# Twelve attention and gated-FFN units on eight cores: one PSUM bank for each half's scores and mix, and a new order of the engines

**Profile.** One profiled execution on the slowest core, in us unless ns is written; L12 is line 12 of the kernel. 1 busy time (PEld: TensorE's weight loads), 2 busy tenths in 40 slices (PEclk: granted clock), 3 DMA queues, 4 the chain that ended last, 5 costly groups with the idle time before them and its releaser, 6 DMA issues.

```text
span 271.2 us, 7671 instructions; the slowest of 8 cores (270.1 to 271.2 us)
## 1 busy us (share of the span) xinstructions
PE 253.7 (94%) x2646; PEld 176.7 (65%) x2646; DVE 231.4 (85%) x585; ACT 192.5 (71%) x354; POOL 162.9 (60%) x182
## 2 busy tenths in 40 slices
PE   8979899998999999999999999999999999998785
PEld 8735676576676577576667667567567567566564
DVE  5798988998998998998998998998998998897624
ACT  6758578588588588588578578678678677678532
POOL 6779393586386387387387377378378377457000
PEclk9999999999999999999999999999999999999999
DMA  6944625805624714723824634823733712303200
GB/s 151 281 147 109 163 84 127 193 17 126 148 80 98 191 49 112 172 69 86 180 73 99 162 92 93 167 75 79 174 101 82 201 56 69 89 4 74 66 10 12
DMA packets 18039, 29.58 MB, mean 109 GB/s; under 512 B 3024, under 2 KB 5328, under 8 KB 18000
## 3 DMA queue, kind: packets, MB, share of 16 engines
q1 hardware_dynamic: 17712, 28.95, 43.1%
q10 hardware_dynamic: 288, 0.13, 0.2%
HBM read 17.14 MB, written 0.13 MB: 64 GB/s over the span
## 4 chain that ended last, share of the span: by engine, by line
PE 58%; DVE 12%; issue 6%; ACT 5%; POOL 3%; ACTq 0%; DVEq 0%; POOLq 0%
PE proj L1324 21%; PE turn L1310 12%; PE mix L1403 8%; PE ffn L1425 7%; PE score L1371 4%; PE score L1358 2%; ACT gate L636 2%; DVE gate L951 2%; POOL rcos L436 1%; DVE hT L977 1%; POOL qkr L443 1%; DVE root L816 1%; DVE peak L879 1%; PE stats L1434 1%; ACT L630 1%
## 5 line engine op out<-in xcount | busy, mean ns | idle before, releaser
L1324 PE MATMUL proj<-wqkv,x_attn 128*128 128x512 f32 x144 | 76.7, 617 | 2.0 <-ACT sq L560 0.5
L436 POOL TENSOR_TENSOR rcos<-rcos,rsin 128x512 f32<-128x512 f32 x24 | 30.5, 1272 | 27.6 <-DVE rsin L857 21.3
L452 POOL TENSOR_TENSOR rsin<-q_raw,tables 128x512 f32<-128x512 f32 x24 | 30.5, 1271 | 22.3 <-ACT q_raw L567 22.3
L459 POOL TENSOR_TENSOR rcos<-rcos,rsin 128x512 f32<-128x512 f32 x24 | 30.5, 1272 | 14.3 <-DVE root_h L820 11.3
L560 ACT ACTIVATE sq<-proj 128x512 f32<-128x512 f32 x48 | 28.2, 599 | 11.4 <-PE proj L1324 6.8
L848 DVE TENSOR_TENSOR rcos<-proj,tables 128x512 f32<-128x512 f32 x48 | 33.0, 688 | 3.6 <-ACT sq L560 2.1
L1310 PE MATMUL turn<-ident,qkr 128*128 128x128 f32 x192 | 30.1, 280 | 2.1 <-POOL qkr L443 0.9
L834 DVE TENSOR_REDUCE ssum<-sq 128x16 f32<-128x1024 f32 x24 | 29.2, 1217 | 3.0 <-ACT sq L560 2.7
L466 POOL TENSOR_TENSOR qkr<-rcos,rnorm 128x512 f32<-128x512 f32 x24 | 25.0, 1043 | 10.5 <-issue 8.4
L1403 PEld LDWEIGHTS mix<-v,pT 128*32 128x32 f32 x768 | 19.8, 109 | 17.5 <-ACT pT L610 10.3
L443 POOL TENSOR_TENSOR qkr<-rcos,rnorm 128x512 f32<-128x512 f32 x24 | 25.0, 1042 | 10.1 <-issue 7.4
(11 more groups left out here) (118 smaller groups left out, 482.9 us busy)
## 6 DMA issues: line engine op xcount, KB each, us to landing
wqkv<-in_Wqkv_dram SPq DMA_DIRECT2D x36, 256.0 KB, 5.2
v<-vn SPq DMA_DIRECT2D x72, 128.0 KB, 2.4
wo<-in_Wo_dram SPq DMA_DIRECT2D x12, 256.0 KB, 5.2
v<-vn SPq DMA_DIRECT2D x36, 64.0 KB, 2.0
w<-in_W_dram SPq DMA_DIRECT2D x6, 342.0 KB, 5.7
w<-in_W_dram SPq DMA_DIRECT2D x6, 192.0 KB, 6.0
rotary<-in_rotary_dram SPq DMA_DIRECT2D x2, 160.0 KB, 6.5
rotary<-in_rotary_dram SPq DMA_DIRECT2D x2, 128.0 KB, 4.8
```

The costliest lines, as they stand in the source:

```text
L436: nc.gpsimd.tensor_tensor(rcos[:, h, K], rcos[:, h, K], rsin[:, h, K], ALU.add).then_inc(k_added[h], 1)
L452: nc.gpsimd.tensor_tensor(halves(rsin[:, h, Q]), halves(q_raw[:, h])[:, :, ::-1, :], rotary_table(u, Q, 1), ALU.mult).then_inc(q_rotated_s ...
L459: nc.gpsimd.tensor_tensor(rcos[:, h, Q], rcos[:, h, Q], rsin[:, h, Q], ALU.add).then_inc(q_added[h], 1)
L1324: nc.tensor.matmul(proj_bank[h if i == V else i][:, :], x_attn[:, tokens(u)], wqkv[:, layer(u) % 2, h, i], start=True, stop=True).then_inc ...
```

**Old kernel.**

- time, median of 3: 274.61 us (273.79 to 274.83)
- the profiled execution's own time: 273.13 us
- its span, slowest core (all cores 270.1 to 271.2): 271.2 us
- TensorE matmul busy: 253.7 us (94%)
- VectorE busy: 231.4 us (85%)
- ScalarE busy: 192.5 us (71%)
- GpSimd busy: 162.9 us (60%)
- granted TensorE clock: 1.00 on all cores

**Reference program.**

```python
x = x + first_attn(layernorm(x)) + layers(layernorm(x))
def layers(x):                                   # six times
    x = attn_layer(shift_tokens(x), Wqkv[i], q_scale[i], k_scale[i], Wo[i]) + x
    x = ffn_layer(shift_tokens(x), ln_g[i], ln_b[i], W1[i], b1[i], W2[i], b2[i]) + x
def attn_layer(x, ...):                          # 16 heads of 64
    q, k, v = split(x @ Wqkv)
    q = rotary(l2norm(q) * qs);  k = rotary(l2norm(k) * ksc)
    sim = q @ k.T * 8, masked to the own window of 32 tokens and the one before
    return (softmax(sim) @ v) @ Wo
def ffn_layer(x, ...):
    a, gate = split((layernorm(x) * g + bln) @ W1 + b1)
    return a * gelu(gate) @ W2 + b2
```

**Change tried.** The scores and the mix of half 0 both go to `score_bank`, those of half 1 both to `mix_bank`. The mask of half 0 waits for the normalised mix of half 0 of the unit before; that of half 1 waits for the layer norm's spread root, which stays in `mix_bank`. `mix` has no wait for its bank any more. In the first attention, `v0` moves to `mix_bank`, and its scores and turned probabilities to `stat_bank`. The lists of all engines are written anew, and in several steps the order of two waits is swapped.

```diff
+        half_bank = [score_bank, mix_bank]
 def mask(u, h):
-    wait_chunk_before(pe, shifted, u, h)
+    if h == 0:
+        wait_unit_before(pe, normed[0], u)
+    else:
+        wait_unit_before(pe, spread_ready, u)
+        if u == 0:
+            pe.wait_ge(v0_ready, 1)
-    nc.tensor.matmul(score_bank[:, :], ident16[:, :], ...
+    nc.tensor.matmul(half_bank[h][:, :], ident16[:, :], ...
 def mix(u, h):
-    wait_chunk_before(pe, normed, u, h)
-    if h == 0:
-        at_least(pe, spread_ready, u)
-    last = nc.tensor.matmul(mix_bank[rows, ...
+    last = nc.tensor.matmul(half_bank[h][rows, ...
```

The repeated step of TensorE, in the order after; marks show what moved against the list before (there the step began at `narrow(s-2, 1)`):

```diff
 mix(s-2, 0)
-mask(s-1, 0)
 turn_probs(s-2, 1)
 project(s-1, 1, K)
 mix(s-2, 1)
 turn_mixed(s-2, 0)
 project(s-1, 1, Q)
 turn_mixed(s-2, 1)
 project_out(s-2, 0)
 project_out(s-2, 1)
 project(s-1, 0, V)
-turn_keys(s-1, 0)
 centre(s-2)
-project(s-1, 1, V)
+mask(s-1, 0)
+turn_keys(s-1, 0)
 variance(s-2)
+project(s-1, 1, V)
 widen_gates(s-2)
-turn_queries(s-1, 0)
 spread_root(s-2)
+turn_queries(s-1, 0)
 widen_values(s-2)
 score(s-1, 0)
 turn_queries(s-1, 1)
 narrow(s-2, 0)
 narrow(s-2, 1)
 narrow(s-2, 2)
+mask(s-1, 1)
 turn_keys(s-1, 1)
-mask(s-1, 1)
-project(s, 0, K)
 turn_probs(s-1, 0)
+project(s, 0, K)
 score(s-1, 1)
 project(s, 0, Q)
```

The repeated step of GpSimd, first before, then after:

```diff
-rotate_queries(s-1, 0)
-add_queries(s-1, 0)
-norm_keys(s-1, 0)
-rotate_queries(s-1, 1)
-add_queries(s-1, 1)
-norm_queries(s-1, 0)
-inverse_root(s-2)
-norm_queries(s-1, 1)
-add_keys(s-1, 1)
-norm_keys(s-1, 1)
-layer_tables(s-1)
-add_keys(s, 0)
+add_queries(s-1, 1)
+add_keys(s-1, 1)
+norm_queries(s-1, 1)
+norm_keys(s-1, 1)
+layer_tables(s-1)
+rotate_queries(s, 0)
+add_queries(s, 0)
+add_keys(s, 0)
+norm_keys(s, 0)
+norm_queries(s, 0)
+rotate_queries(s, 1)
+inverse_root(s-1)
```

ScalarE copies `key_out(s, 0)` after `value_out(s, 0)`; VectorE takes `reciprocals(s-1, 0)` and `rotate_sin(s, 0)` ahead of `rotate_cos(s, 0, K)`, and `rotate_cos(s, 0, Q)` right behind `sum_squares(s, 0)`. In the last unit, cut to the core:

```diff
 # ScalarE
-gelu(10, 2)
-query_out(11, 1)
-load_table(10, ACT.Exp)
-key_out(11, 1)
-numerators(11, 0)
-probs_out(11, 0)
-numerators(11, 1)
+query_out(11, 1)
+gelu(10, 2)
+key_out(11, 1)
+load_table(10, ACT.Exp)
+numerators(11, 0)
+numerators(11, 1)
+probs_out(11, 0)
 # TensorE: score(11, 0), score(11, 1), turn_probs 0 and 1, mix 0 and 1 in a row,
 # narrow(10, 0..2) moved behind turn_mixed(11, 0)
 # VectorE
+peaks(11, 0)
+below_peak(11, 0)
+peaks(11, 1)
+below_peak(11, 1)
 scale_values(10)
```

More of the change, by code:

```diff
@@ L492, in _ @@
             norm_queries(0, 0)
[L493 to L516, removed]
+            for s in range(1, 11):
                 add_queries(s - 1, 1)
-                norm_queries(s - 1, 0)
-                inverse_root(s - 2)
+                add_keys(s - 1, 1)
                 norm_queries(s - 1, 1)
-                add_keys(s - 1, 1)
                 norm_keys(s - 1, 1)
                 layer_tables(s - 1)
+                rotate_queries(s, 0)
+                add_queries(s, 0)
                 add_keys(s, 0)
[L526 to L529, removed]
+                norm_keys(s, 0)
+                norm_queries(s, 0)
+                rotate_queries(s, 1)
+                inverse_root(s - 1)
             add_queries(10, 1)
-            norm_queries(10, 0)
-            inverse_root(9)
+            add_keys(10, 1)
             norm_queries(10, 1)
-            add_keys(10, 1)
             norm_keys(10, 1)
@@ L538, in _ @@
             add_queries(11, 0)
+            add_keys(11, 1)
+            norm_keys(11, 0)
             rotate_queries(11, 1)
+            norm_queries(11, 0)
             add_queries(11, 1)
[L541 to L542 removed]
             inverse_root(10)
             norm_queries(11, 1)
[L545 removed]
             norm_keys(11, 1)
@@ L695, in _ @@
             query_out(0, 0)
+            first_exp()
+            square(1, 0, Q)
             square(1, 0, K)
-            square(1, 0, Q)
-            first_exp()
             query_out(0, 1)
@@ L701, in _ @@
             key_out(0, 1)
-            copy_queries(1, 0)
+            first_probs_out()
             probs_out(0, 0)
[L704 to L724, removed]
+            for s in range(2, 12):
+                numerators(s - 2, 1)
+                copy_queries(s - 1, 0)
+                probs_out(s - 2, 1)
+                mixed_out(s - 2, 0)
+                square(s - 1, 1, Q)
+                mixed_out(s - 2, 1)
+                copy_queries(s - 1, 1)
+                square(s - 1, 1, K)
+                load_table(s - 2, ACT.Gelu)
+                square_centred(s - 2)
+                value_out(s - 1, 0)
+                key_out(s - 1, 0)
+                value_out(s - 1, 1)
+                query_out(s - 1, 0)
+                gelu(s - 2, 0)
+                gelu(s - 2, 1)
+                gelu(s - 2, 2)
+                load_table(s - 2, ACT.Exp)
+                query_out(s - 1, 1)
                 numerators(s - 1, 0)
@@ L830, in sum_squares @@
                 if live(u):
-                    for i in (K, Q):
+                    for i in (Q, K):
                         dve.wait_ge(squared[i][h], u + 1)
@@ L1086, in _ @@
             sum_squares(1, 0)
+            peaks(0, 1)
+            inverse_norms(1, 0, (0,))
+            below_peak(0, 1)
             denominators(0, 0)
-            rotate_cos(1, 0, Q)
-            peaks(0, 1)
-            reciprocals(0, 0)
-            below_peak(0, 1)
-            normalise(0, 0)
-            inverse_norms(1, 0, (0,))
-            rotate_sin(1, 1)
-            inverse_norms(1, 0, (1, 2))
-            denominators(0, 1)
-            first_added()
-            inverse_norms(1, 0, (3, 4))
-            reciprocals(0, 1)
-            inverse_norms(1, 0, (5, 6))
-            rotate_cos(1, 1, K)
-            normalise(0, 1)
-            inverse_norms(1, 0, (7,))
+            inverse_norms(1, 0, (1,))
+            reciprocals(0, 0)
+            first_added()
+            normalise(0, 0)
+            inverse_norms(1, 0, (2,))
+            denominators(0, 1)
+            rotate_cos(1, 0, Q)
+            reciprocals(0, 1)
+            inverse_norms(1, 0, (3, 4, 5))
+            normalise(0, 1)
+            rotate_cos(1, 1, K)
+            rotate_sin(1, 1)
+            inverse_norms(1, 0, (6, 7))
             rotate_cos(1, 1, Q)
+            add_attention(0)
             sum_squares(1, 1)
-            add_attention(0)
-            inverse_norms(1, 1, (0,))
             scale_channels(0)
             variance_eps(0)
-            inverse_norms(1, 1, (1, 2, 3, 4))
+            inverse_norms(1, 1, (0, 1, 2, 3, 4, 5, 6, 7))
             add_folded(0, 1)
-            inverse_norms(1, 1, (5,))
             spread_out(0)
-            inverse_norms(1, 1, (6,))
             scale_gates(0)
-            inverse_norms(1, 1, (7,))
             scale_values(0)
@@ L1120, in _ @@
             gated(0, 1)
+            peaks(1, 0)
             gated(0, 2)
-            peaks(1, 0)
             below_peak(1, 0)
@@ L1125, in _ @@
             denominators(1, 0)
-            reciprocals(1, 0)
+            rotate_sin(2, 0)
             rotate_cos(2, 0, K)
-            rotate_sin(2, 0)
             peaks(1, 1)
             below_peak(1, 1)
+            reciprocals(1, 0)
             sum_squares(2, 0)
+            rotate_cos(2, 0, Q)
+            inverse_norms(2, 0, (0,))
             normalise(1, 0)
             denominators(1, 1)
-            inverse_norms(2, 0, (0, 1))
+            inverse_norms(2, 0, (1,))
             reciprocals(1, 1)
-            inverse_norms(2, 0, (2,))
-            rotate_cos(2, 0, Q)
-            inverse_norms(2, 0, (3,))
+            inverse_norms(2, 0, (2, 3))
             normalise(1, 1)
+            inverse_norms(2, 0, (4,))
             rotate_cos(2, 1, K)
-            inverse_norms(2, 0, (4, 5, 6, 7))
+            inverse_norms(2, 0, (5,))
             rotate_sin(2, 1)
+            inverse_norms(2, 0, (6, 7))
             rotate_cos(2, 1, Q)
@@ L1145, in _ @@
             sum_squares(2, 1)
-            inverse_norms(2, 1, (0,))
             scale_channels(1)
             variance_eps(1)
-            inverse_norms(2, 1, (1, 2, 3, 4, 5, 6, 7))
+            inverse_norms(2, 1, (0, 1, 2, 3, 4, 5, 6))
             spread_out(1)
             add_folded(1, 1)
-            for s in range(3, 10):
+            for s in range(3, 11):
+                inverse_norms(s - 1, 1, (7,))
                 scale_gates(s - 2)
@@ L1169, in _ @@
                 sum_squares(s, 0)
+                rotate_cos(s, 0, Q)
+                inverse_norms(s, 0, (0,))
                 normalise(s - 1, 0)
+                inverse_norms(s, 0, (1,))
                 denominators(s - 1, 1)
-                inverse_norms(s, 0, (0, 1))
+                inverse_norms(s, 0, (2,))
                 reciprocals(s - 1, 1)
-                inverse_norms(s, 0, (2,))
-                rotate_cos(s, 0, Q)
                 inverse_norms(s, 0, (3,))
                 normalise(s - 1, 1)
+                inverse_norms(s, 0, (4,))
+                rotate_sin(s, 1)
+                inverse_norms(s, 0, (5, 6))
                 rotate_cos(s, 1, K)
-                inverse_norms(s, 0, (4, 5, 6, 7))
-                rotate_sin(s, 1)
+                inverse_norms(s, 0, (7,))
```

(171 more changed lines are left out.)

241 lines of the change are left out of this document (41 added, 200 removed).

**Estimate beforehand.** TensorE was taken to bound the steady part, but not the tail. From 274.61 us, 2 for the units and 2 for the tail gave 270.6, set to 271.3 for caution; 8 times in 10 between 267.8 and 275.6.

**After the run.** Slower: a run takes 14.4% more time than it did.

The changed kernel takes 314.28 us (median of 4, 311.90 to 314.91) against 274.72 us; the ratio is 1.1437, with an interval of 1.1358 to 1.1516. The forecast was 271.3 us.

What follows compares the result with a forecast made beforehand.

Steps and rivals of the forecast that it cites:

- The change takes away no matmul and shortens no operation: Repeated units: with the work unchanged, at most 2.48/80 of the time, some 0.6 us a unit, can be won.
- TensorE bounds the repeated units: Ten units of about 20.4 us: TensorE busy 77.52 of 80 us, VectorE 72.03; gain taken as 0.2 us a unit.
- The additions behind the layer norm's root: GpSimd, half 1: key addition moves ahead of the query norm, filling 0.91 us idle; chain starts about 0.5 us earlier.
- the way to slower: Half 1's queries wait for two 1.27 us additions; TensorE stalls 0.5 us a unit, 277.6 us; slower by over 0.5%: 0.17.
- The tail gives 2 us: Last unit's softmax: second exponential comes right behind the first, less about 0.5 us for later starts; 2 us less.
- The head loses some idle time: Start of the kernel: a gain under 1 us, left out of the sum.
- The separate banks lift only waits that are hidden in the repeated units: Half 1's mask and mix no longer wait for half 0; those two waits are hidden behind other matmuls.

**Why the prediction was wrong.**

The changed kernel took 314.28 us where 271.3 were forecast and 274.72 measured before. The main cause of the 39.6 us more: the new order of GpSimd and VectorE lays GpSimd's additions and rotation products of 512 elements per partition over VectorE's small root steps of 16 elements (the chain of eight that makes the inverse norms of queries and keys), and a step that starts while such an operation runs doesn't end before it does. A step of 0.17 us then takes up to 1.3 us. The 192 steps of the kernel grew from 42.2 to 80.7 us in sum, and the span by 38.8 us. That the two are so close is partly chance, since some of the longer time is waits that follow from the steps; but in a repeated unit too, five blocked steps take 3.85 us more than short ones where the two of before took 0.46 more, and the unit grew by 3.40. With the steps replaced by reciprocals, which are not blocked (and leave out the root), and all else as in the changed kernel, it took 265.87 us instead of 314.28; the same reciprocals in the old kernel took 280.89 instead of 274.72.

The Trainium skill, page "SBUF — State Buffer", section "Who interferes with whom", states that VectorE and GpSimd share a pair of SBUF ports: a VectorE instruction with two SBUF inputs contends with a GpSimd instruction that reads SBUF, one in a two-port mode contends with GpSimd as well, and whichever issues first holds the pair for its whole instruction while the other is blocked. The traces agree for GpSimd's operations on 512 elements: all 60 steps of over 0.3 us in the changed kernel end 0.02 to 0.05 us behind such an operation (46 behind an addition, 12 behind a rotation product, 2 behind a norm). `tensor_scalar`, which by the page can enter a two-port mode, is blocked too (0.17 us alone, up to 1.19). Products that read one input from PSUM keep 0.69 us over a running addition, reductions with their one input in SBUF 0.68, and reciprocals their 0.25. For one GpSimd operation the traces differ from the rule, and the measurement decides: the layer norm's root (`rstd`, one element per partition, both inputs in SBUF) is recorded for 0.55 us, and the 22 steps that start inside it in the changed kernel keep 0.17 to 0.18 us.

- The change takes away no matmul and shortens no operation, so the units were added up with the durations of the rows of before. This is the step that failed: it put the lengthening of operations at nothing. The lists hold the same operations, but their lengths depend on what runs beside them, and VectorE's 231.4 us became 265.8. The trace of before already had the sign: a mean of 0.289 us for a step that took 0.17 at other places of the same trace. In its tail one step lasted 0.82 us from 243.65, until a GpSimd norm that began at 243.39 was over.
- TensorE bounds the repeated units, 0.6 us a unit at most can be won, and 0.2 were counted. The ceiling was about right: with unblocked steps the changed kernel needs 19.84 us a unit (`project_out` of unit 1 at 53.02, of unit 9 at 211.74 us), 0.66 less than the 20.50 of before. But VectorE was read as an engine with 10% to spare (72.03 of 80 us), and it was the one that the change made longer. In the slow kernel TensorE is busy for 66.37 of 80 us, and VectorE still for 71.71.
- The additions behind the layer norm's root fill 0.91 us in which GpSimd was idle. They did, and that stretch was where VectorE made its root steps: before, GpSimd's norm began at 144.13, 0.14 us after the last of them ended (143.82 + 0.17). GpSimd's idle time was what let them run short. The prediction named exactly these two additions as the way to slower, but priced them as a later start of the norm (0.5 us net a unit, 277.6 us in all). The norm did come late, since the root it multiplies by was blocked twice, and a unit grew by 3.4 us (20.50 to 23.90). The three steps of half 0 that are blocked in each unit, for 2.22 us in place of 0.51, stood in no part of the prediction.
- The tail gives 2 us, as the last softmax no longer waits between its halves. This step was about right, and hidden by the blocking. From the last unit's first scores to the end of its second exponential the changed kernel needs 4.60 us instead of 6.68, and from those scores to the end 21.1 instead of 22.6. The stretch ahead of them, from `project_out` of unit 9 on, grew from 29.4 to 34.1 us, so that the whole rest went from 52.0 to 55.2. With unblocked steps that stretch is back at 29.4 us, and a core whose TensorE clock stayed at 1.00 needs 50.4 us for the whole (212.26 to 262.7): 1.6 of the 2 us are there. The slowest core of that run shows 52.2 us (211.74 to 263.9): after a stretch in which its TensorE was busy for 3.35 of 5.90 us, it was granted 0.54 of full speed from 246.9 to 250.6 us, for the most part the lower of the two levels (1.2 and 2.4 GHz), and the two mixes there took 1.92 and 1.94 us instead of 1.08 and 1.06.
- The head loses some idle time, under 1 us, which was left out. It cost 8.4 us (`project_out` of unit 1 at 63.63 instead of 55.19), and with unblocked steps it gains 2.2 us (53.02).
- The separate banks lift only waits that are hidden in the repeated units. Right: the banks with the old order took 274.28 us, a ratio of 1.0001 (0.9972 to 1.0029).

How the loss is shared between the engines' lists: the changed kernel with GpSimd's old list takes 291.94 us, and the old kernel with GpSimd's new list 309.95. So GpSimd's order alone brings 22.3 us of loss on top of the other new lists and 35.8 on top of the old ones (309.95 against 274.12 in the same series): the shares don't add up, because the two lists decide together which step meets which GpSimd operation. VectorE's list by itself wasn't put back or tried alone. With the old GpSimd list, VectorE's new list meets GpSimd at its first two steps (0.60 and 0.81 us in the mean); with the new GpSimd list, VectorE's old list meets it at steps five and six (0.97 and 0.64 us).

A slower TensorE clock was a rival: it was granted at 0.89 to 0.97 on average in the slow kernel and at 1.00 before. It is at most a small part: a core at 0.892 took 309.3 us and one at 0.967 took 308.0 us in the same execution, and TensorE's matmuls were busy for 255.4 us in sum, against 253.7 before.

What stays open: how much of the 48.4 us between the changed kernel and its unblocked form is the blocked steps themselves (80.7 - 47.5 = 33.2 us in sum) and how much are waits and clock that follow from them. A GpSimd operation that only writes, in the place of the additions, wasn't tried.

**What to carry to other kernels.**

An operation's duration isn't a constant that a new order leaves alone: where VectorE works on small all-SBUF operands, look at what GpSimd runs in the same microsecond, and treat GpSimd's idle time there as in use. Before an order is judged by what it hides, compare the means of the small groups with their shortest instances; a mean well above says that some are already blocked. In a chain of tiny steps, each step can catch a large GpSimd operation, so two additions behind each other cost two blocked steps, 2.48 us (1.29 and 1.19) in place of 0.34 here. And before a new order is given up for its time, look for what it runs into: here it was 39.6 us slower, and 5% faster than the old order with reciprocals, which aren't blocked, in both (265.87 against 280.89 us).

**What the runs showed of the hardware.**

- A blocked VectorE instruction is recorded as busy, not as idle with a releaser: the 192 root steps of the changed kernel show 80.7 us of busy time and under 4 us of idle before them. Engine shares alone make the engine look loaded, not stopped.
- The block goes by the form of the instruction. On 16 elements, `scalar_tensor_tensor`, `tensor_tensor` and `tensor_scalar` go from 0.17 to as much as 1.3 us, while `reciprocal` stays near 0.25 us over the same GpSimd addition.
- It goes by the GpSimd operation too: over operations on 512 elements the steps are blocked, while over the layer norm's root on one element per partition, recorded for 0.55 us, they keep 0.17 to 0.18 us.
- GpSimd is hardly slowed in turn here: its additions take 1.27 us and its norms 1.04 us in the mean in both kernels, and at most 1.31 and 1.09 in the changed one.
